# Local attention: the logarithm of a late norm sum goes ahead of the next exponential on ScalarE, and the rotation is drained ahead of the output scaling on VectorE

### What does this kernel compute?

```python
h = shift_token(x)
q, k, v = split(h @ wqkv[l])                 # 8 heads of 64
q = l2norm(q) * q_scale ; k = l2norm(k) * k_scale
q, k = rotary_xpos(q, k)                     # q*cos*scale + rotate_half(q)*sin*scale, k with 1/scale
# windows of 512 queries, keys of the window itself and of the one before
sim = 8 * q @ k.T ; masked outside (i - 512 <= j <= i)
o = softmax(sim) @ v
x = x + o @ wo[l]
# then x = x + ffn(layernorm(shift_token(x)))
```

### What was edited?

On ScalarE, `n_scalar` is split into the logarithm (`n_ln`) and the root (`n_root`). For a unit whose N slot is the second slot (y) of a step, called late, the logarithm now stands ahead of the exponential of the following step, and the root right behind that exponential, ahead of `sums_scalar`; before, both stood behind the exponential and `sums_scalar`. On VectorE, in the step t = 1 of each pair, `nrm_vector` now stands behind the first slot (`slot_vector(ve, use)`, the draining of the rotation or of an output projection) instead of ahead of it. The work itself, and the order on TensorE, are the same.

```diff
--- before.py
+++ after.py
@@ -1349,11 +1349,17 @@
             w_tensor(pe, 24 + f, f % 4)
 
     def n_scalar(sc, m):
+        n_ln(sc, m)
+        n_root(sc, m)
+
+    def n_ln(sc, m):
         sc.wait_ge(S("n_mm").h, S("n_mm").at((l, m)))
         if m:
             sc.wait_ge(S("rn").h, S("rn").at((l, m - 1)))
         sc.activation(lnr[:], pb[:, n_bank(m), :], AF.Ln, bias=b.s_cf[:, 1:2]).then_inc(
             S("ln").h, S("ln").tick((l, m)))
+
+    def n_root(sc, m):
         sc.wait_ge(S("ln").h, S("ln").at((l, m)))
         if m >= 2:
             sc.wait_ge(S("qk_l").h, S("qk_l").at((l, m - 2)))
@@ -1392,6 +1398,8 @@
             sc.wait_ge(S("gl_neg").h, S("gl_neg").at("all"))
         late = None
         for g, (w, c, t) in enumerate(STEPS):
+            if late is not None:
+                n_ln(sc, late)
             sc.wait_ge(S("sl_mm").h, S("sl_mm").at((l, g)))
             if g >= 5:
                 sc.wait_ge(S("avl_mm").h, S("avl_mm").at((l, g - 5)))
@@ -1399,10 +1407,10 @@
             p0, b0 = 2 * (g % 5), 2 * (g % 2)
             sc.activation(pt[:, p0:p0 + 2, c0:QB], pb[:, b0:b0 + 2, c0:QB], AF.Exp, bias=b.negl[:, l:l + 1]).then_inc(
                 S("pl_exp").h, S("pl_exp").tick((l, g)))
+            if late is not None:
+                n_root(sc, late)
             if t == 0 and (w or c):
                 sums_scalar(sc, w if c else w - 1, c - 1 if c else 3)
-            if late is not None:
-                n_scalar(sc, late)
             late = None
             if (w, c, t) in F_ROOT:
                 f_root_scalar(sc, F_ROOT[(w, c, t)])
@@ -1614,14 +1622,14 @@
         out_vector(ve, 2)
         late = None
         for w, c, t in STEPS:
-            if t == 1 and (w or c):
-                nrm_vector(ve, w if c else w - 1, c - 1 if c else 3)
             if (w, c, t) in F_MEAN:
                 f_mean_vector(ve, F_MEAN[(w, c, t)])
             if (w, c, t) in F_VAR:
                 f_var_vector(ve, F_VAR[(w, c, t)])
             use = x_slot(w, c, t)
             slot_vector(ve, use)
+            if t == 1 and (w or c):
+                nrm_vector(ve, w if c else w - 1, c - 1 if c else 3)
             if p_unit(w, c, t) is not None:
                 p_vector(ve, p_unit(w, c, t))
             slot_vector(ve, y_slot(w, c, t))
```

### What does the profiler show before the change?

One profiled execution on the slowest core, in us unless ns is written; L12 is line 12 of the kernel. 1 busy time (PEld: TensorE's weight loads), 2 busy tenths in 40 slices (PEclk: granted clock), 3 DMA queues, 4 the chain that ended last, 5 costly groups with the idle time before them and its releaser, 6 DMA issues. The chain is left out here.

```text
span 2455.7 us, 30303 instructions; the slowest of 8 cores (2445.6 to 2455.7 us)
## 1 busy us (share of the span) xinstructions
PE 2154.9 (88%) x10058; PEld 849.1 (35%) x10058; DVE 986.9 (40%) x1503; ACT 1109.7 (45%) x1246; POOL 117.5 (5%) x186
## 2 busy tenths in 40 slices
PE   4899999999987767887999999997888899999992
PEld 1332222222222323333444444443333344444341
DVE  2223223322334775567223222136667323324424
ACT  3478778898894435554222011004555223022211
POOL 2000000000000000000000000000000000001112
PEclk8999999999998878999999999999999999999996
DMA  9000000000012720000444465440000244435665
GB/s 129 9 10 1 9 9 1 10 10 1 1 69 94 205 88 1 1 1 18 70 77 69 71 104 90 73 92 1 1 1 18 52 77 71 71 67 84 101 96 70
DMA packets 47010, 124.19 MB, mean 51 GB/s; under 512 B 11648, under 2 KB 16000, under 8 KB 45456
## 3 DMA queue, kind: packets, MB, share of 16 engines
q0 software_dynamic: 33120, 95.76, 23.9%
q1 hardware_dynamic: 13744, 26.51, 3.2%
HBM read 192.24 MB, written 17.30 MB: 85 GB/s over the span
## 5 line engine op out<-in xcount | busy, mean ns | idle before, releaser
L718 ACT ACTIVATE arena<-psD,negb 128x1024 bf16<-128x1024 f32 x512 | 548.0, 1117 | 98.0 <-PE psD L601 97.1
L1732 PE MATMUL psF<-arena 128*128 128x512 bf16 x1408 | 332.5, 379 | 12.9 <-DMA arena<-w1t 7.8
L1752 PE MATMUL psF<-arena 128*128 128x512 bf16 x1408 | 312.8, 384 | 15.6 <-DMA arena<-w2t 15.6
L1840 ACT ACTIVATE arena<-psF,s_b1i 128x512 bf16<-128x512 f32 x168 | 115.4, 687 | 450.2 <-PE psF L1736 449.2
L1736 PE MATMUL psF<-arena 128*128 128x512 bf16 x1344 | 317.5, 379 | 0.0
L1908 DVE SCALAR_TENSOR_TENSOR arena<-psF,s_b1i,arena 128x512 bf16<-128x512 f32 (+1 forms) x176 | 132.1, 751 | 451.9 <-ACT arena L1840 436.1
L617 PE MATMUL psD<-arena 128*128 128x512 bf16 x1024 | 304.6, 390 | 0.5 <-ACT arena L718 0.4
L601 PE MATMUL psD<-x_res 64*128 64x512 bf16 x1024 | 202.0, 389 | 23.8 <-ACT arena L718 15.7
L1752 PEld LDWEIGHTS psF<-arena 128*128 128x128 bf16 x1408 | 138.9, 99 | 187.2 <-issue 25.5
L1732 PEld LDWEIGHTS psF<-arena 128*128 128x128 bf16 x1408 | 136.1, 98 | 184.2 <-issue 24.8
L1736 PEld LDWEIGHTS psF<-arena 128*128 128x128 bf16 x1344 | 131.6, 98 | 158.5
(11 more groups left out here) (237 smaller groups left out, 2042.2 us busy)
## 6 DMA issues: line engine op xcount, KB each, us to landing
arena<-w1t POOLq DMA_DIRECT2D x84, 512.0 KB, 5.4
arena<-w2t POOLq DMA_DIRECT2D x32, 704.0 KB, 6.3
x_res<-xq SPq DMA_DIRECT2D x4, 2048.0 KB, 9.7
yT<-x_res SPq DMA_DIRECT2D x8, 1024.0 KB, 10.3
yT<-x_res POOLq DMA_DIRECT2D x32, 256.0 KB, 8.8
arena<-wkvh POOLq DMA_DIRECT2D x6, 1024.0 KB, 13.7
x_res<-xq POOLq DMA_DIRECT2D x4, 1024.0 KB, 31.3
x_res<-wqk POOLq DMA_DIRECT2D x8, 512.0 KB, 5.1
```

The costliest lines, as they stand in the source:

```text
L718: sc.activation(pt[:, sl:sl + 2, :], pb[:, 2 * (gi % 2):2 * (gi % 2) + 2, :], AF.Exp, bias=negb[:, gi // 16:gi // 16 + 1], scale=0.125).th ...
L1732: mm = pe.matmul(pb[:, sg, :], w1b[:, jp, ci, 0:128], xh[:, sg, ci, :], start=(ci == 0), stop=(ci == 7))
L1752: mm = pe.matmul(pb[:, bank, :], w2b[:, fp, j, :], G[:, j, o:o + QB], start=(j == 0), stop=(j == NJ - 1))
L1840: sc.activation(gel[:, sg, :], pb[:, 2 + sg, :], AF.Gelu, bias=b.s_b1i[:, l, 2 * j + 1:2 * j + 2]).then_inc(S("gelu").h, S("gelu").tick((l ...
```

### How long did it take before?

| | |
|---|---|
| time, median of 3 (range) | 2463.71 us (2458.92 to 2661.96) |
| time of the profiled execution | 2457.62 us |
| its span on the slowest core (core 4) | 2455.7 us |
| TensorE busy / VectorE busy / ScalarE busy, whole span | 2154.9 / 986.9 / 1109.7 us |
| 900 to 1150 us (most of the first local attention), busy TensorE in its 50 us stretches | 38.2, 39.6, 45.2, 44.9, 39.7 us |
| granted TensorE clock there | 0.90, 0.90, 0.97, 0.97, 0.93 |
| ScalarE busy there | 23.8, 26.6, 32.0, 28.3, 30.9 us |
| VectorE busy there | 31.0, 30.5, 30.3, 34.2, 40.8 us |

### What was expected?

The prediction took local attention to be bound by bank 7's passing between engines, not engine throughput or DMA. VectorE's 14 us minus ScalarE's 3 gave 11 a layer, 22 for both, about 18 after other waits: 2463.7 to 2446 us, range 2428 to 2463.

### What happened to the run time?

The kernel now needs 1.6% less time.

| | before | after |
|---|---|---|
| ratio of times, after to before (95% interval) | | 0.9843 (0.9819 to 0.9867) |
| time of the profiled execution | 2457.62 us | 2423.59 us |
| first local attention on core 4, first scores to first feed-forward matmul | 260.6 us | 241.7 us |
| granted TensorE clock over it | 0.93 | 0.96 |

Some executions of either kernel take over 2600 us whatever the kernel; the ratio compares only undisturbed ones. The saving is all in local attention. On core 4 the first layer's phase is 18.9 us shorter (260.6 to 241.7 us) and the second layer's 21.3 us (262.6 to 241.3 us).

The account below looks back on a forecast made before the run.

Parts of the forecast that it names:

- the handing on of bank 7 between engines: Local attention: TensorE's gaps come from bank 7, passed to the next small matmul only after VectorE or ScalarE empties it.
- the ScalarE half: Logarithm ahead of the exponential: nearly neutral, a net loss of 0.2 us for each of 16 late units, 3 us a layer.
- ScalarE would idle for the N matmul and delay the exponential: Late units: ScalarE idles until the N matmul is done, and the exponential ends up to 1.8 us later than before.
- the way to a slower kernel: Step t = 1: late exponentials stop scores 1.3 us, 16 times in each layer, 42 us; VectorE returns only 28; 2478 us.
- the VectorE half: Draining ahead of output scaling: ten N matmul waits each 1.1 us shorter, plus 3 us of clock, 14 us a layer.
- The clock: Projection units behind the N matmul's waits: an estimated 3 us a layer of lost clock regained through the VectorE order.
- some of the gain comes back as waits elsewhere: Both local attention layers: of 22 us saved, some returns as waits elsewhere, which leaves about 18 us.

### Why was the prediction wrong: the logarithm also stood behind the softmax sums?

The main cause of the 39 us (ratio 0.9843, 0.9819 to 0.9867) is on ScalarE, in six steps of the whole program. There, the logarithm that frees PSUM bank 7 stood behind the three activations of the softmax sums, which themselves first waited for the last value product of the pair. With the full change but the logarithm put back behind the sums in those steps alone, the kernel was some 23 us slower than with the full change (ratio to the kernel before 0.9938, 0.9922 to 0.9954, against 0.9843). The remaining 15 us are the order on VectorE, which alone gave 14.

- *That local attention is bound by the handing on of bank 7 between engines: right.* Waits for the logarithm, for the draining (VectorE multiplying the rotation out of the bank) and for the exponential were 32.4 us of the first layer's 260.6 before and 17.1 after, and the phase became 18.9 us shorter.
- *That the ScalarE half is nearly neutral and costs 6 us in two layers: wrong, and this is the step that failed.* The sum compared the logarithm's new place only with the exponential of 1.10 us. It left out that in the steps t = 0 the three activations of the sums stood between the two, though the diff shows it. In the traced first layer the N matmul that the logarithm waits for had ended at 918.6 us and the logarithm ran at 921.41; TensorE waited 2.74, 2.85 and 2.85 us in three such steps, and behind the second and the third the next eight matmuls took 3.18 and 2.93 us instead of 1.89, at the fallen clock. With the ScalarE half alone the kernel was 20 us faster (0.9917, 0.9899 to 0.9935). The row of waits for the logarithm pointed at it: 12.2 us in 10 waits, but the longest 2.9 us, more than an exponential of 1.1 us can explain.
- *That ScalarE would idle for the N matmul and delay the exponential: right in kind.* The scores' wait for the exponential rose from 2.0 to 5.7 us in the first layer, in eight waits; that each of 16 late exponentials would stop the scores by 1.3 us, the way to a slower kernel, did not come. The loss was balanced by less waiting for the logarithm and for the draining: with the logarithm behind the exponential but ahead of the sums, the kernel took 0.9830 (0.9815 to 0.9846) of the time before, the same as the full change within the intervals. So getting ahead of the exponential was worth nothing that can be measured; getting ahead of the sums was the gain.
- *That the VectorE half gives 28 us, from ten waits shortened by 1.1 us in each layer and 3 us of clock: the mechanism right, the size too large.* Alone it gave 14 us (0.9942, 0.9924 to 0.9960). The waits for the draining fell from 16.5 to 8.9 us in the first layer of core 4, by 7.6 and not 11. The term took all ten waits of the N matmul as standing behind the scaling; six of them did, and each of these became 1.4 us shorter, while the other four, of 0.45 to 0.85 us, did not. Some 2 us came back as waits for other instructions, so that TensorE's idle time fell by 5.5 us a layer (47.5 to 42.0, median). The clock was priced right: busy time fell by 2.7 us a layer (212.9 to 210.2). With the ScalarE half alone the waits for the draining also fell, from 16.5 to 13.4 us, so part of them hung on the late logarithm and not on the scaling; the way by which they did is not shown.
- *That some of the gain comes back as waits elsewhere, leaving 18 of 22 us: not borne out.* The halves alone gave 20 and 14 us, the whole 39, and the difference between 34 and 39 is within the intervals. In TensorE's idle time the halves simply add up: 7.9 and 5.5 us a layer alone, 13.3 together.
- *The clock.* The full change cut TensorE's busy time in the first layer by 5.5 us for the same matmuls, at a granted clock of 0.96 instead of 0.93. Somewhat under a third of the saving is thus clock. The prediction had 3 us of it a layer, all from VectorE; with the logarithm back behind the sums in three steps of a layer alone, busy time was 3.6 us higher (210.9 against 207.3), and that part it lacked. In the first window of core 4, where two of them were, the clock rose from 0.89 to 0.96, and the VectorE half alone left it at 0.89.

The two misses had opposite signs, 26 us too little for ScalarE and 14 too much for VectorE, and partly hid each other.

That a ready instruction does not pass a waiting one is also what the Trainium skill states ("TensorE: Matmul & The Clock Gate", section "Architectural detail: the array is 16× 32×32, not 1× 128×128"): the queues of ScalarE and VectorE are strict FIFO. The trace agrees: the logarithm, whose input was done at 918.6 us, stayed behind the sums, which waited until 919.58 while ScalarE was idle.

How the 23 us of the six steps divide can be read from the phases with complete records. With the logarithm back behind the sums in those steps TensorE was idle for 41.5 us a layer, with the full change for 34.2; busy for 210.9 and 207.3. For two layers that is about 15 us of waits and about 7 us of clock. Open: whether the root's earlier place, which came with the logarithm's, adds anything of its own.

### What carries over to other kernels?

When an instruction moves in an in-order stream, list everything that it now passes, in each kind of step, and ask of each whether it waits on something of its own: a short operation behind one that waits costs that wait too, and the time of all that stand between. Here passing three activations, which waited 1.0 us for TensorE and then took 1.8 us, was worth some 23 us in six steps, and passing an exponential of 1.1 us was worth nothing that can be measured. Count in how many of the waits in a row the thing that is moved really stands ahead: it was six of ten here. Read the longest wait of a row beside its total; where it is longer than the operation that was blamed, something else stands in front as well. Price the halves of a change apart, since errors of opposite sign look like a small miss.

### What did the runs show that was not expected?

What a wait of about 3 us costs depends on whether the clock falls with it. In the first window of the first layer, with two of the long waits (2.74 and 2.85 us), the kernel before took 47.7 to 48.6 us on the eight cores, at a granted clock of 0.86 to 0.89. With the ScalarE half alone it took 38.6 to 41.1 us, at 0.92 to 1.00, so by the medians (47.9 and 41.1) 6.8 us less for 5.6 us of waits. With the full change but the logarithm behind the sums at t = 0, seven cores took 47.4 to 49.4 us at 0.83 to 0.89; one, with the same two waits, kept a clock of 0.96 and took 44.0 us.
